# Two tiles' expert look-up and one block's up-products moved into the slots of a state-space scan

## The diff under test

Tile 0's look-up on VectorE moves from slots 131 to 138 (the y chain of block 3) to slots 125 to 129 (lanes of the scan), and its softmax (`soften`, `normalize`) from the retrieval phase to slots 128 and 130. Tile 1's scores and look-up move from the retrieval phase to slots 131 to 138. The up-products of block 1 move from slots 131 to 140 to slots 124 to 131, into one PSUM bank for all but the last. Block 0's silu is one instruction at slot 116, where it was two at slots 112 and 118; block 1's runs at slot 140, where it was the first work of the retrieval phase. The retrieval loses its first turn, and its rise products (the up-products of blocks 2 and 3) run one turn later (`LEAD` 0 for 1). The buffer for block 1 lies elsewhere. The product `late_product` stays where it was.

```diff
...
@@ -990,26 +979,28 @@
 TABLES = 8 + UP_HALVES - 1
 EARLY_BLOCKS = 2
 PIECES = (NBLK - EARLY_BLOCKS) * UPT // 2
-LEAD = 1
+LEAD = 0
 EARLY_JOBS = ([("keys", 0), ("keys", 1)] + [("up", 0, m) for m in range(UPT)] + [("private", 0)]
-              + [("scores", 0), ("scores", 1)] + [("up", 1, m) for m in range(UPT)])
+              + [("scores", 0, 0), ("scores", 0, 1)] + [("up", 1, m) for m in range(UPT)]
+              + [("scores", 1, 0), ("scores", 1, 1)])
 EARLY_AT = {job: n for n, job in enumerate(EARLY_JOBS)}
-LATE_UP = EARLY_AT["up", 1, 0]
-EARLY_PE = {105: [("keys", 0)], 106: [("keys", 1)], 107: [("up", 0, 0)], 108: [("up", 0, 1)], 110: [("up", 0, 2)],
-            111: [("up", 0, 3)], 113: [("up", 0, 4)], 114: [("up", 0, 5)], 116: [("up", 0, 6)], 117: [("up", 0, 7)],
-            119: [("part", 0, 0)], 120: [("part", 0, 1)], 122: [("part", 0, 2)], 123: [("part", 0, 3)],
-            125: [("scores", 0)], 126: [("scores", 1)], 131: [("up", 1, 0)], 132: [("up", 1, 1)],
-            133: [("up", 1, 2)], 134: [("up", 1, 3)], 135: [("up", 1, 4)], 136: [("up", 1, 5)],
-            139: [("up", 1, 6)], 140: [("up", 1, 7)]}
-EARLY_ACT = {106: [("keys", 0)], 107: [("keys", 1)], 108: [("up", 0, 0)], 109: [("up", 0, 1)], 111: [("up", 0, 2)],
-             112: [("up", 0, 3), ("silu", 0)], 114: [("up", 0, 4)], 115: [("up", 0, 5)], 117: [("up", 0, 6)],
-             118: [("up", 0, 7), ("silu", 1)], 124: [("private", 0)], 126: [("scores", 0)], 127: [("scores", 1)],
-             132: [("up", 1, 0)], 133: [("up", 1, 1)], 134: [("up", 1, 2)], 135: [("up", 1, 3)], 136: [("up", 1, 4)],
-             137: [("up", 1, 5)], 139: [("up", 1, 6)], 140: [("up", 1, 7)]}
-FIRST_TOPS, FIRST_PLACES, FIRST_BESTS, FIRST_LOOK_UP = 131, 133, 136, 138
+EARLY_BANK = {("up", 1, UPT - 1): 0, ("scores", 1, 0): 1, ("scores", 1, 1): 1}
+EARLY_PE = {105: [("keys", 0)], 106: [("keys", 1)], 107: [("up", 0, 0)], 108: [("up", 0, 1)], 109: [("up", 0, 2)],
+            110: [("up", 0, 3)], 111: [("up", 0, 4)], 112: [("up", 0, 5)], 113: [("up", 0, 6)], 114: [("up", 0, 7)],
+            117: [("part", 0, 0)], 118: [("part", 0, 1)], 119: [("part", 0, 2)], 120: [("part", 0, 3)],
+            122: [("scores", 0, 0)], 123: [("scores", 0, 1)], 124: [("up", 1, 0)], 125: [("up", 1, 1)],
+            126: [("up", 1, 2)], 127: [("up", 1, 3)], 128: [("up", 1, 4)], 129: [("up", 1, 5)], 130: [("up", 1, 6)],
+            131: [("up", 1, 7), ("scores", 1, 0)], 132: [("scores", 1, 1)]}
+EARLY_ACT = {106: [("keys", 0)], 107: [("keys", 1)], 108: [("up", 0, 0)], 109: [("up", 0, 1)], 110: [("up", 0, 2)],
+             111: [("up", 0, 3)], 112: [("up", 0, 4)], 113: [("up", 0, 5)], 114: [("up", 0, 6)], 115: [("up", 0, 7)],
+             116: [("silu", 0)], 121: [("private", 0)], 123: [("scores", 0, 0)], 124: [("scores", 0, 1)],
+             125: [("up", 1, 0)], 126: [("up", 1, 1)], 127: [("up", 1, 2)], 128: [("soften", 0), ("up", 1, 3)],
+             129: [("up", 1, 4)], 130: [("up", 1, 5)], 131: [("up", 1, 6)], 132: [("up", 1, 7), ("scores", 1, 0)],
+             133: [("scores", 1, 1)], 140: [("silu", 1)]}
+EARLY_DVE = {125: ("tops", 0), 126: ("places", 0), 127: ("bests", 0), 129: ("look_up", 0), 130: ("normalize", 0),
+             133: ("tops", 1), 134: ("places", 1), 136: ("bests", 1), 138: ("look_up", 1)}
 LOADS_AT = {103: ("keys",), 104: ("up",), 105: ("down",), 107: ("tables",), 109: ("small",), 111: ("down_table",),
             113: ("up_table", 0), 115: ("up_table", 1)}
-LATE_RISE = 197536
 
 
 class Retrieval:
@@ -1057,8 +1048,7 @@
         rise_at, self.kept = nc.sbuf_base - P * TWIN * 2, nc.sbuf_base
         self.wq = s.sb("wq", [KHD, 2 * RHEADS, PRIV])
         self.keys = s.sb("keys", [KHD, 2 * RHEADS, KEYS])
-        self.first_rise = s.sb_over("first_rise", [P, UPT, BLK], rise_at)
-        self.late_rise = s.sb_above("late_rise", [P, UPT, BLK], LATE_RISE)
+        self.early_rise = [s.sb_over("early_rise0", [P, UPT, BLK], rise_at)]
         self.start, self.end = start, nc.sbuf_base
         self.b_dram = [nc.dram_tensor(f"re_b{n}", (P * SLOTS,), BF16).ap() for n in range(2)]
         names = ("sim_product sim_ready sim_read soft_in soft_ready split_ready w_ready turned turned_ready "
...
@@ -1113,21 +1104,26 @@
         sp.dma_start(self.b_all[:, :, :].rearrange("p t k -> p (t k)"), self.b_dram[T % 2].partition_broadcast(P)
                      ).then_inc(self.S["b_spread"], 16)
 
-    def bank_is_free(self, pe, job, banks):
-
-        n, scores = EARLY_AT[job], EARLY_AT["scores", 0]
-        if 0 < n <= scores:
-            pe.wait_ge(self.early_free, n)
-        if scores < n <= LATE_UP:
-            pe.wait_ge(self.S["sim_ready"], n - scores)
-        if n >= LATE_UP + 2:
-            pe.wait_ge(self.early_free, n - 3)
-        return banks[0] if n < LATE_UP else banks[(n - LATE_UP) % 2]
+    def early(self, block, m):
+
+        return self.rise[0][:, :] if block and m == UPT - 1 else self.early_rise[block][:, m, :]
+
+    def bank(self, pe, job, banks):
+
+        n, of = EARLY_AT[job], EARLY_BANK.get(job, 2)
+        before = [m for m in range(n) if EARLY_BANK.get(EARLY_JOBS[m], 2) == of]
+        if before:
+            scored = sum(j[0] == "scores" for j in EARLY_JOBS[:before[-1] + 1])
+            if EARLY_JOBS[before[-1]][0] == "scores":
+                pe.wait_ge(self.S["sim_ready"], scored)
+            else:
+                pe.wait_ge(self.early_free, before[-1] + 1 - scored)
+        return banks[of]
 
     def early_tensor(self, pe, job, banks):
         nc, M = self.nc, self.M
         if job[0] == "keys":
-            bank, half = self.bank_is_free(pe, job, banks), job[1]
+            bank, half = self.bank(pe, job, banks), job[1]
             pe.wait_ge(self.keys_loaded, 2 * 16)
             for n in range(RHEADS):
                 last = nc.tensor.matmul(bank[:, n * KEYS:(n + 1) * KEYS], self.wq[:, half * RHEADS + n, :],
...
@@ -1143,48 +1139,88 @@
                                         M.xT[:, c, block * BLK:(block + 1) * BLK], start=(c == 0), stop=(c == KD - 1))
             last.then_inc(self.early_full, 1)
         if job[0] == "part":
-            part = job[2]
+            _, block, part = job
+            to = banks[EARLY_BANK.get(("private", block), 2)]
             if part == 0:
-                self.bank_is_free(pe, ("private", 0), banks)
-            pe.wait_ge(self.early_silu, part // 2 + 1)
+                self.bank(pe, ("private", block), banks)
+                pe.wait_ge(self.early_silu, block + 1)
             for m in (2 * part, 2 * part + 1):
-                last = nc.tensor.matmul(banks[0][:, :], self.wd[:, m, :], self.first_rise[:, m, :], start=(m == 0),
+                last = nc.tensor.matmul(to[:, :], self.wd[:, m, :], self.early(block, m), start=(m == 0),
                                         stop=(m == UPT - 1))
             if part == UPT // 2 - 1:
                 last.then_inc(self.early_full, 1)
         if job[0] == "scores":
-            bank, m = self.bank_is_free(pe, job, banks), job[1]
-            nc.tensor.matmul(bank[:, 0:RHEADS * KEYS], self.h[:, 0:P],
+            _, T, m = job
+            bank = self.bank(pe, job, banks)
+            nc.tensor.matmul(bank[:, 0:RHEADS * KEYS], self.h[:, T * P:(T + 1) * P],
                              self.wk[:, m * RHEADS * KEYS:(m + 1) * RHEADS * KEYS], start=True, stop=True
                              ).then_inc(self.early_full, 1)
 
     def early_scalar(self, act, job, banks):
         nc = self.nc
         if job[0] == "silu":
-            half = slice(job[1] * UPT // 2, (job[1] + 1) * UPT // 2)
-            act.wait_ge(self.early_free, EARLY_AT["up", 0, (job[1] + 1) * UPT // 2 - 1] + 1)
-            nc.scalar.activation(self.first_rise[:, half, :], self.first_rise[:, half, :], ACT.Silu
-                                 ).then_inc(self.early_silu, 1)
-            nc.scalar.preload_act_table_set("natural_log_exp_and_others")
+            rise = self.early_rise[job[1]]
+            act.wait_ge(self.early_free, EARLY_AT["up", job[1], UPT - 1] + 1 - 2 * job[1])
+            last = nc.scalar.activation(rise[:, :, :], rise[:, :, :], ACT.Silu)
+            if job[1]:
+                last = nc.scalar.activation(self.early(1, UPT - 1), self.early(1, UPT - 1), ACT.Silu)
+            last.then_inc(self.early_silu, 1)
+            if job[1] == 0:
+                nc.scalar.preload_act_table_set("natural_log_exp_and_others")
+            return
+        if job[0] == "soften":
+            self.soften(act, job[1])
             return
         n = EARLY_AT[job]
         act.wait_ge(self.early_full, n + 1)
-        bank = banks[0] if n < LATE_UP else banks[(n - LATE_UP) % 2]
+        bank = banks[EARLY_BANK.get(job, 2)]
         if job[0] == "keys":
             of = slice(job[1] * RHEADS * KEYS, (job[1] + 1) * RHEADS * KEYS)
             last = nc.scalar.activation(self.wk[:, of], bank[:, 0:RHEADS * KEYS], ACT.Copy)
         if job[0] == "up":
```

(128 more changed lines are left out.)

## The program it belongs to

```python
# L1_attn: selective scan, 16 states
dt = jax.nn.softplus(dt_r @ W_dt.T + b_dt)
dA = jnp.exp(jnp.einsum('bld,dn->bldn', dt, A))
dBX = jnp.einsum('bld,bln,bld->bldn', dt, Bm, x)
_, h = jax.lax.associative_scan(comb, (dA, dBX), axis=1)
y = jnp.einsum('bldn,bln->bld', h, Cm)
...
x = _layernorm(x + y)
...
# L1_ffn: retrieval
h = act(jnp.einsum('btd,cd->btc', hidden_states, W_up) + b_up)     # act = silu
h = jnp.einsum('btc,pc->btp', h, W_down) + b_down
q = jnp.einsum('btp,rp->btr', h, W_q)
sim = jnp.einsum('pbthn,hkpn->pbthk', q, keys)
scores, idx = lax.top_k(sim, K_PER_HEAD)
all_scores = (sx[..., :, None] + sy[..., None, :]).reshape(b, t, N_HEADS, K_PER_HEAD * K_PER_HEAD)
sc, pk = lax.top_k(all_scores, K_PER_HEAD)
indices = jnp.take_along_axis(all_indices, pk, axis=-1)
z = jnp.einsum('btd,bthkd->bthk', h, down_embed[indices])
z = act(z * jax.nn.softmax(sc, axis=-1))
out = jnp.einsum('bthk,bthkd->btd', z, up_embed[indices])
```

## Baseline

| | |
|---|---|
| Time, median of 3 runs | 1847.03 us (1841.43 to 1851.47) |
| The profiled execution | 1832.75 us, its span 1830.9 us |
| TensorE matmuls busy | 1669.5 us, 91% of the span |
| VectorE busy | 1149.2 us, 63% |
| ScalarE busy | 890.1 us, 49% |
| GpSimd busy | 558.9 us, 31% |
| Mean granted TensorE clock | 0.979 of full |

### Profiler output for the unedited kernel

One profiled execution on the slowest core, in us unless ns is written; L12 is line 12 of the kernel. 1 busy time (PEld: TensorE's weight loads), 2 busy tenths in 40 slices (PEclk: granted clock), 3 DMA queues, 4 the chain that ended last, 5 costly groups with the idle time before them and its releaser, 6 DMA issues. The chain is left out here.

```text
span 1830.9 us, 41952 instructions
## 1 busy us (share of the span) xinstructions
PE 1669.5 (91%) x16332; PEld 1309.3 (72%) x16332; DVE 1149.2 (63%) x2897; ACT 890.1 (49%) x1584; POOL 558.9 (31%) x468
## 2 busy tenths in 40 slices
PE   7999999999999899499998998767799999999998
PEld 6888888888888678277665766323477777787777
DVE  1024443434444377422488989899698879999994
ACT  4433333233333344255676776553665546566663
POOL 2234333424424340380187877653100000000000
PEclk9999999999999999799999999989999999999999
DMA  2000000000100210442353644731212111212120
GB/s 97 20 1 27 12 13 26 22 4 26 26 0 26 65 53 1 163 107 85 108 172 111 181 148 131 217 120 62 93 49 95 48 48 60 95 49 95 61 95 25
DMA packets 74803, 129.98 MB, mean 71 GB/s; under 512 B 13536, under 2 KB 40288, under 8 KB 72424
## 3 DMA queue, kind: packets, MB, share of 16 engines
q1 hardware_dynamic: 73548, 126.09, 21.9%
q10 hardware_dynamic: 1116, 1.98, 0.3%
HBM read 125.28 MB, written 2.77 MB: 70 GB/s over the span
## 5 line engine op out<-in xcount | busy, mean ns | idle before, releaser
L564 POOL TENSOR_TENSOR g_sb_squares_sum<-g_sb_squares_sum,at_sb_qT 128x512 f32<-128x512 f32 x64 | 81.7, 1276 | 310.3 <-ACT at_sb_qT L495 310.3
L1622 POOL TENSOR_TENSOR mo_sb_bx<-mo_sb_dtx,mo_sb_bs 128x1024 f32<-128x1024 f32 x64 | 152.3, 2380 | 79.0 <-DVE mo_ps_a L1820 57.9
L2267 ACT ACTIVATE re_sb_z<-re_ps_misc 128x512 bf16<-128x512 f32 x192 | 107.4, 594 | 127.2 <-PE re_ps_misc L2071 82.5
L1812 DVE TENSOR_TENSOR mo_ps_h<-mo_ps_h,mo_sb_gate 128x512 f32<-128x512 f32 x100 | 69.5, 696 | 114.9 <-ACT mo_ps_h L1658 114.9
L1820 DVE TENSOR_TENSOR_SCAN mo_ps_a<-mo_ps_a,mo_sb_bx 128x512 f32<-128x512 f32 x104 | 123.1, 1217 | 6.0 <-ACT mo_ps_a L1739 5.0
L526 DVE COPY at_sb_state<-at_ps_state_sum 128x128 f32<-128x128 f32 x64 | 18.5, 289 | 168.9 <-PE at_ps_state_sum L440 168.9
L2159 PE MATMUL re_ps_out<-re_sb_up,re_sb_W 128*128 128x256 f32 x512 | 122.0, 383 | 0.9 <-ACT re_sb_W L2252 0.9
L2159 PEld LDWEIGHTS re_ps_out<-re_sb_up,re_sb_W 128*128 128x128 f32 x512 | 96.3, 192 | 18.4 <-issue 3.9
L535 DVE SCALAR_TENSOR_TENSOR g_sb_gated<-at_ps_out,at_sb_nw,g_sb_gated 128x512 f32 x64 | 48.0, 751 | 94.3 <-ACT at_sb_qT L495 94.3
L1671 ACT ACTIVATE mo_sb_gatedL<-mo_ps_h 128x512 fp32r<-128x512 f32 x100 | 59.9, 599 | 87.8 <-PE mo_ps_h L1484 87.2
L495 ACT ACTIVATE at_sb_qT<-at_ps_out 128x512 f32<-128x512 f32 x64 | 38.2, 597 | 127.4 <-PE at_ps_out L456 127.4
(11 more groups left out here) (286 smaller groups left out, 4713.9 us busy)
## 6 DMA issues: line engine op xcount, KB each, us to landing
re_sb_b_all<-re_b SPq DMA_DIRECT2D x16, 2048.0 KB, 8.4
mo_sb_bs<-mo_bc SPq DMA_DIRECT2D x64, 256.0 KB, 3.8
mo_sb_cs<-mo_bc SPq DMA_DIRECT2D x64, 256.0 KB, 3.5
mo_sb_gate<-mo_gates SPq DMA_DIRECT2D x36, 256.0 KB, 3.8
mo_sb_w<-in_w_dram SPq DMA_DIRECT2D x10, 640.0 KB, 9.2
at_sb_w<-in_qkv_w_dram SPq DMA_DIRECT2D x18, 256.0 KB, 3.1
mo_sb_gate<-mo_gates SPq DMA_DIRECT2D x20, 192.0 KB, 3.3
mo_sb_gate<-mo_gates SPq DMA_DIRECT2D x16, 224.0 KB, 3.2
```

The lines of the kernel that those rows point to most:

```text
L564: nc.gpsimd.tensor_tensor(part, part, qT[n][:, :], ALU.add).then_inc(summed, 1)
L1622: nc.gpsimd.tensor_tensor(bx[l % 2][:, :, :], dtx[:, :, :], bs[l % NS][:, :].unsqueeze(1).broadcast_to([P, KD, BLK]), ALU.mult).then_inc(b ...
L2267: nc.scalar.activation(z[:, n, :, 4 * j:4 * j + 4, :], misc[j % 2][:, :].rearrange("p (r a t) -> p a r t", r=4, a=2), ACT.Copy).then_inc(S ...
```

## On the chip

The edit cost 0.94% of the run time.

| | before | after |
|---|---|---|
| Time, median of 5 runs | 1844.75 us | 1860.99 us (1854.73 to 1868.65) |
| Ratio | | 1.0094, 95% interval 1.0064 to 1.0124 |
| The profiled execution, its span | 1832.75 us, 1830.9 us | 1859.38 us, 1857.5 us |
| Granted TensorE clock in it | 0.979 | 0.966 |

The kernel became slower by 0.94%, about 17 us (the two medians lie 16.2 us apart); 6 were forecast.

What follows compares the result with a forecast made beforehand. VectorE was taken to set the pace in the scan's last lanes, TensorE to be nearly full from the first gather on. Terms: +10 at the scan's end, -6.7 before the gather, +3 behind it: +6 us, 1853 us, range 1841 to 1865.

Steps and rivals of the forecast that it cites:

- Step 1: Last lanes of the scan: VectorE has no holes, so tile 0's look-up moved there ends the scan about 12.5 us later.
- Step 2: Scan, silu burst: the single burst takes back the second one's 2.53 us stall, leaving net +10 us at the scan's end.
- Step 3: Scan's end to first gather: -6.7 us, from the rise product's 3.70 and an estimated 3 despite later y statistics.
- Step 4: Behind the first gather: the moved rise product costs +3 us, as TensorE has only 1.40 us free in 15.
- The rival that the loss is TensorE's clock, through its gaps: Follow-up moving only tile 0's look-up into the scan: TensorE's list unchanged, so time within 3 us of before; no chance given.

## Looking back

### Why the forecast was right about the direction and too small

The forecast was 1853 us, 6 us slower than the 1847.03 us then known, with a range of 1841 to 1865 us. Measured were 1860.99 us, inside the range, and 17 us (0.94%) slower. It called a difference within half a per cent the likeliest; that was wrong, since the whole interval of the ratio, 1.0064 to 1.0124, lies above.

**The main cause** is where the two look-ups were put. With both of them back in their old places (tile 0's softmax and tile 1's scores went with them) and all the rest of the change kept, the kernel took 1842.89 us where the kernel before took 1841.64, ratio 1.0003 (0.9982 to 1.0025). The larger part is tile 0's: moving its look-up alone into the scan of the kernel before cost 0.73%, 13 us. Tile 1's part is smaller, and its size rests on the traces: with its look-up taken out of the last y chain of the changed kernel the ratio was 1.0062, but this interval (1.0028 to 1.0096) overlaps that of the changed kernel. Less the 6.9 us of a chance stall, told of below, where a profile had it, the spans of the profiles lie above that of the kernel before by 19.7 us for the changed kernel, 13.5 us for tile 0's look-up moved alone, 15.6 us for the changed kernel without tile 1's look-up in the y chain, and 1.6 us with both look-ups back.

In the profile of the changed kernel the 19.7 us stand in three places (together 20.5; the part ahead of them was 0.9 us shorter). From block 3's residual to the last scan work it took 13.2 us more without the stall (forecast: 10), from there to the first gather 1.5 us less (forecast: 6.7 less), and from the gather to the end 8.8 us more (forecast: 3 more). All three misses lie on the same side, so none made up for another.

**Step 1, that VectorE is full in the last lanes, so that the work moved there is paid in full: right.** The forecast took 12.5 us; with that change alone the last scan work came 12.4 us later, the chance stall apart. In the kernel before VectorE was busy for all of a window of 23 us at the scan's end, so the busy time alone was enough to see it.

**Step 2, that the merged silu burst gives 2.5 us back, so that the scan ends 10 us later: wrong.** VectorE's stall behind the burst shrank only from 2.53 to 2.04 us in the three profiles without the chance stall (to 1.16 us in that of the changed kernel, which had it). And the other half of the same change, one up-product in each slot, goes with a longer stall at block 3's step chain, 4.89 us instead of 2.12. With both look-ups back, the stretch from block 3's residual to the last scan work was still 1.4 us longer than before. In the changed kernel that stretch took 134.5 us, where it was 114.4; less the 6.9 us of the chance stall that is 13 us more, and not 10. Two variants with tile 0's look-up in the scan and without that stall had 128.1 us, 13.7 more.

**Step 3, that the first gather comes 6.7 us earlier after the scan, since tile 1's look-up delays the y statistics by only 3 us: wrong in size.** The gather came 1.5 us earlier (49.5 us after the last scan, 51.0 before). The rise product taken out gave its 3.7 us. The y statistics came 5.6 us later and not 3: their input came 1.2 us later than before, and then VectorE was still busy with tile 1's tops and places for 4.45 us. The 4.87 us that it waited for tile 1's scores cost nothing by themselves, since the statistics' own input came after that wait. Tile 0's look-up, which stood there before, had not held the statistics up (they waited 1.80 us for their input). And what the forecast set against that delay, the scores gone and the burst sooner, was worth 3.8 us from the last flip to the first z product (7.2 us instead of 11.1), where 6 would have been needed: the forecast put the two together, less the delay of 3, at a gain of 3 us. The 0.5 us left over stand between statistics and last flip. With the look-up behind the phase change the gather came 41.1 us after the last scan, 8.5 us sooner than in the changed kernel; 4.45 of these are the tops and places, 2.1 the part between statistics and normalisation, where a part of a look-up stood in the kernel before too, and 1.7 a faster TensorE ahead of the statistics. With the same work only moved behind the statistics the gather came 5.4 us sooner, 1.7 of them again TensorE's. But in that profile the first turn behind it took 5.5 us longer, so a gain in time by the order alone is not shown.

**Step 4, that a rise product moved behind the gather costs 3 us there: too small.** The change makes each of the rise products (the up-products of blocks 2 and 3) one turn of the retrieval later. The shortest turns with such a product take about 33.5 us, the shortest without one 29.5 us; turn 8, which has one now, took 38.2 us. Putting the products back one turn earlier made that 29.5 us again and the stretch from the first gather to the end 5.5 us shorter, while the gather came 2.6 us later. So a product taken off the start costs more than its own 3.7 us at the end. Of the surplus over 33.5 us, the most part is a gap of 2.9 us inside that turn's gather, in which TensorE waits for nothing that the profile shows. It is there in all five kernels with the products one turn later (2.86 to 3.74 us), and 0.20 to 0.57 us in the three others. A lower clock adds the rest where it comes: two of the five had this turn at a granted clock of 1.00, with 36.6 and 36.7 us, the changed kernel at 0.96, with 38.2. What makes the gap is open. So is the remaining 3.3 us of the 8.8: in five profiles whose programs are the same from the first gather on, this stretch took from 520.5 to 529.5 us. In time this step couldn't be resolved (1.0091 with the products back, 1.0094 without).

**The rival that the loss is TensorE's clock, through its gaps, does not explain the whole.** Between the last scan and the first gather the mean granted clock was 0.93 before and 0.72 in the changed kernel, but it was 0.74 with both look-ups back, where the loss was gone. And moving tile 0's look-up left TensorE's list untouched and cost 13 us; in the trace the scan's last stretch alone became 12.4 us longer. But the clock takes a share there: TensorE ran dry beside the look-up (busy 15.54 of 33.45 us), its mean granted clock in the last 33 us of the scan fell from 1.00 to 0.82, its last group of sums took 3.78 us instead of 1.98, and the y sum behind it came 1.8 us later. That used up part of what the emptied y chain should have given back, and in the end the chain gave back nothing. In the changed kernel the last group of sums and the up-product behind it took 2.70 and 2.91 us, in the two variants with a changed place of tile 1's look-up 1.98 and 1.88, which is 1.7 us on the way to the y statistics.

**What only looks like an effect.** The profiles before and after differ by 26.6 us and the medians by 16.2. In the changed kernel's profile TensorE ran at half rate around slots 105 to 107, and VectorE stalled 7.99 us there instead of 1.07 us. The windows of the changed kernel, and of the kernel with tile 1's look-up behind the statistics:

```profile
core 0: us, PE busy (x) PEld busy (x) DVE busy (x) ACT busy (x) POOL busy (x), PEclk, DMA share, GB/s
1155.00:1175.00 20.00, 18.31 (x44) 10.50 (x44) 11.73 (x14) 5.11 (x9) 11.22 (x5) 0.50 0.89 269
```

```profile
1155.00:1175.00 20.00, 17.49 (x58) 8.44 (x59) 15.96 (x20) 9.08 (x15) 14.04 (x7) 0.91 0.84 244
```

The column PEclk, the granted clock, is 0.50 here and 0.91 there, for the same part of the program. Half rate means the lower level, 1.2 GHz. The stall stands in four of eight profiles, one of them with the program of the kernel before up to that slot, and is missing in the other four, three of which have the changed program up to that slot. So it belongs to the execution and not to the change. How many of the executions without a profile had it isn't known, so the medians can't be freed of it.

### What to carry to other kernels

Slots of a pipeline aren't free because they are numbered: look at the busy time of the engine that gets the work, and if it has no hole there, the moved work is paid in full, here 12.4 us for a look-up that takes 12.6. When work is moved into a short serial chain, follow that engine's instruction order and ask which step of the chain then stands behind it. Moving it behind the steps that others wait for was worth 3.7 us at the first gather here; whether such a gain lasts to the end has to be looked up as well, for in that profile the next turn took 5.5 us longer. And work taken off the start of a pipeline that is full on the same engine can come back with a surcharge at the other end: 2.6 us gained at the start cost 5.5 us behind it here.

### What the runs showed of the hardware

ScalarE's table switch costs its load and nothing else that could be seen. In the kernel before, the copy ahead of the first burst ends at 1187.42 us, and the burst begins right behind the load:

```profile
1186.73 0.69 ACT L1178 ACTIVATE re_sb_first_rise<-mo_ps_h,re_sb_bu 128x512 f32<-128x512 f32 x1 [2.07 <-PE mo_ps_h L1142]
1187.44 1.28 ACT L1166 ACT_TABLE_LOAD   x1
1188.73 1.91 ACT L1166 ACTIVATE re_sb_first_rise<-re_sb_first_rise 128x2048 f32<-128x2048 f32 x1
1190.66 1.28 ACT L1168 ACT_TABLE_LOAD   x1
```

The Trainium skill, "ScalarE: Activation LUTs", section "What ACT_TABLE_LOAD costs", gives about 1283 ns for the load and a drain of about 1380 ns beside it. The trace agrees on the load, 1.28 us, and shows no drain: 0.02 us stand before it and 0.01 us behind. So merging two bursts is worth 2.6 us of ScalarE time by the rows, two loads of 1.28 us, one into the silu table and one back. On VectorE, which waits for ScalarE behind the burst, about 0.5 us of that arrived (a stall of 2.04 instead of 2.53 us).
